# Raw rows for the first eight groups: gathers from x, transformed on TensorE, in one block with the preparation

### What does this kernel compute?

```python
h = (x @ W).reshape(N, 4, 24)                       # N = 6250, 96 columns
a_src = einsum('nhd,hd->nh', h, att_src)
a_dst = einsum('nhd,hd->nh', h, att_dst)
e = leaky_relu(a_src[src] + a_dst[dst], 0.2)        # one row per edge
e = exp(e - segment_max(e, dst)[dst])
out = segment_sum(e / segment_sum(e, dst)[dst] * h[src], dst) + gat_bias
z = x + out @ proj_W.T + proj_b
x = layernorm(x + ln_g * layernorm(z) + ln_b)
# second layer: K[src] * Q[dst] * E, exp, weighted sum of V[src], layer norm
```

### What was edited?

The first three blocks become one block in which each engine runs the three parts one after another, ordered by semaphores alone. GpSimd loads the source indices of the first eight groups by themselves and gathers the rows of x for them at once; TensorE turns these rows and multiplies them by W and the source vectors (100 columns), and ScalarE keeps the result in `got_x`, from which VectorE takes the first eight groups. GpSimd's gathers from T0 begin with group 8. The raw rows and `got_x` lie in the room of the second accumulator, which VectorE clears at the end of the first edge loop in place of GpSimd at the start. GpSimd's casts and ScalarE's copy of W go to VectorE, four edge tables share a room with `x1` and `own`, some loads change queues, and parameters are loaded after the stores of T0.

The core of the diff (moved indentation left out):

```diff
+    idx_0 = sb("idx_0", [P, RING, QUAD], I32)
+    edge_rows = lambda n: s.room_1[0:z.GP, n * 2 * GE:(n + 1) * 2 * GE].rearrange("t (k e) -> t k e", k=2)
+    dst_f, src_f, down, rel_f = (edge_rows(n) for n in range(4))
...
+        act.dma_start(idx_0[:, :, :], d.src[0:RING * GE].rearrange("(g p j) -> p g j", p=P, j=QUAD)).then_inc(idx_0_in, 16)
...
+        for g in range(RING + 1):
+            if g < RING:
+                turned(z.NXG + g, GE)
+            if g > 0:
+                act.wait_ge(h_done, z.NXG + g)
+                act.activation(s.got_x[:, g - 1, :, :].rearrange("p j c -> p (j c)"),
+                               ps_h[(z.NXG + g - 1) % PAR][:, 0:QUAD * ACC0], ACT.Copy).then_inc(s.x_kept, 1)
+            if g == RING // 2:
                 for k in range(2):
                     act.wait_ge(rel_made, k + 1)
...
+        def turn_raw(g):
+            lot = z.NXG + g
+            pe.wait_ge(s.gathered[g], 16 * QUAD)
+            pe.wait_ge(s.xt_copied, lot - PAR + 1)
+            for j in range(QUAD):
+                ins = pe.transpose(ps_x[lot % PAR][0:D, j * P:(j + 1) * P], s.raw_x[:, g, j, :], s.ident[:, :])
+            ins.then_inc(x_turned, 1)
+        def multiply_raw(g):
...
+            for j in range(QUAD):
+                ins = pe.matmul(ps_h[lot % PAR][:, j * ACC0:(j + 1) * ACC0], x_t[:, lot % PAR, j * P:(j + 1) * P],
+                                w_x[:, 0:ACC0], start=True, stop=True)
+            ins.then_inc(h_done, 1)
+        turn_raw(0)
+        for g in range(RING):
...
+            if g + 1 < RING:
+                turn_raw(g + 1)
+            multiply_raw(g)
...
 # GpSimd, first part
                 pool.memset(zero_rows[:, :], 0.0).then_inc(zero_set, 1)
-                pool.wait_ge(src_in, 16 * (len(spans) + 1))
-                for k in range(2):
-                    pool.tensor_copy(src_f[:, k, :], src_i[:, k, :]).then_inc(src_made, 1)
-                pool.wait_ge(dst_in, 16 * (len(spans) + 6))
-                pool.wait_ge(tail_in, 16)
-                for k in range(2):
-                    pool.tensor_copy(dst_f[:, k, :], dst_i[:, k, 0:GE]).then_inc(dst_made, 1)
-                pool.memset(s.acc[0][:, z.N:z.NPAD], 0.0).then_inc(ones_set, 1)
-                pool.memset(s.acc[1][:, :], 0.0).then_inc(ones_set, 1)
-                pool.wait_ge(ones_set, 5)
+        pool.wait_ge(idx_0_in, 16)
+        for g in range(RING):
+            for j in range(QUAD):
+                pool.indirect_dma_start(s.raw_x[:, g, j, :], None, d.x,
+                                        bass.IndirectOffsetOnAxis(ap=idx_0[:, g, j:j + 1], axis=0)).then_inc(s.gathered[g], 16)
...
 # GpSimd, first edge loop
+        pool.wait_ge(s.prep, 8)
+        pool.wait_ge(s.idx_copied, 2)
+        pool.wait_ge(s.mx_done, 1)
+        pool.wait_ge(s.t0_stored, 16 * s.t0_parts)
...
-                    for g in range(z.G):
-                        pool.wait_ge(msg_done, base + (g + 1))
+            for g in range(RING, z.G):
+                if g < 2 * RING:
+                    pool.wait_ge(s.x_kept, g - RING + 1)
+                pool.wait_ge(msg_done, base + (g + 1 if g >= 2 * RING else g - RING + 1))
...
 # VectorE, first edge loop
-                        dve.wait_ge(gathered[k % RING], rounds * 64 + 64)
+                early = isinstance(it, int) and it == 0
+                rows = s.got_x[:, k, :, :] if early else got[:, k, :, :]
+                if early:
+                    dve.wait_ge(s.x_kept, k + 1)
+                else:
+                    dve.wait_ge(gathered[k], p * ((z.NIT - 1) * 64) + it * 64 + 64)
...
                 dve.wait_ge(pass_set, 4)
+        dve.memset(s.acc[1][0:ACC1, :], 0.0).then_inc(s.ones_set, 1)
+        dve.wait_ge(s.ones_set, 5)
...
+            parts = [phase(nc, z, d, s, early) for phase in (first_phase, exact_max_phase, edge_phase0)]
+            with nc.Block(no_gpsimd_drain=True) as block:
+                @block.gpsimd
+                def _(pool):
+                    for part in parts:
+                        part[3](pool)
...
```

More of the change, by code:

```diff
@@ new lines, in scalar @@
+                                   rel_f[:, k, :].rearrange("t (p j) -> t j p", j=QUAD), ACT.Copy).then_inc(s.rel_16_made, 1)
+                act.wait_ge(s.rel_16_made, 2)
+                act.dma_start(d.REL.rearrange("(k t) e -> t k e", k=2), rel_16[:, :, :]).then_inc(s.rel_stored, 16)
+            if g in (RING // 2, RING - 2):
+                k = int(g == RING - 2)
+                act.wait_ge(s.rel_turned, k + 1)
+                act.activation(s.rel[:, k * z.GP:(k + 1) * z.GP, :].rearrange("p g j -> p j g"),
+                               ps_r[:, 0:QUAD * z.GP].rearrange("p (j g) -> p j g", j=QUAD),
+                               ACT.Copy).then_inc(s.rel_copied, 1)
@@ new lines, in tensor, with turn, multiply, lanes @@
+    def tensor(pe):
+        def turn(g):
+            if g >= PAR:
+                pe.wait_ge(s.xt_copied, g - PAR + 1)
+            pe.wait_ge(x_in[x_cut_of(g)], 16 * len(bands(NP)))
+            for j, b in enumerate(blocks_of(g)):
+                ins = pe.transpose(ps_x[g % PAR][0:D, j * NP:(j + 1) * NP], s.x_sb[0:NP, b, :], s.ident[0:NP, 0:NP])
+            ins.then_inc(x_turned, 1)
+        def multiply(g):
+            pe.wait_ge(s.xt_copied, g + 1)
+            if g >= PAR:
+                pe.wait_ge(s.h_copied, g - PAR + 1)
+            for j, b in enumerate(blocks_of(g)):
+                ins = pe.matmul(ps_h[g % PAR][0:NP, j * ROW0:(j + 1) * ROW0], x_t[:, g % PAR, j * NP:(j + 1) * NP],
+                                w_x[:, :], start=True, stop=True)
+            ins.then_inc(h_done, 1)
+        def lanes(out, rows, k, done):
+            for j in range(QUAD):
+                ins = pe.transpose(out[:, j * z.GP:(j + 1) * z.GP],
+                                   rows[:, k, :].rearrange("t (p j) -> t j p", j=QUAD)[:, j, :],
+                                   s.ident[0:z.GP, 0:z.GP])
+            ins.then_inc(done, 1)
+        pe.wait_ge(w_in, 16 * 2)
+        pe.transpose(ps_w[0:D, 0:D], w_raw[:, :], s.ident[0:D, 0:D]).then_inc(w_turned, 1)
+        turn(0)
+        pe.wait_ge(w_copied, 1)
+        pe.wait_ge(att_made, 2)
+        pe.matmul(ps_m[0:D, 0:2 * H0], w_t[:, :], attm[:, :, :].rearrange("p a h -> p (a h)"),
+                  start=True, stop=True).then_inc(comp_done, 1)
+        turn(1)
+        pe.wait_ge(w_x_made, 2)
+        for g in range(z.NXG):
+            if 1 < g + 1 < z.NXG:
+                turn(g + 1)
+            multiply(g)
+            if g == z.NXG // 2 - 1:
+                pe.wait_ge(src_made, 1)
+                lanes(ps_i, src_f, 0, idx_turned)
+                pe.wait_ge(s.idx_copied, 1)
+                pe.wait_ge(src_made, 2)
+                lanes(ps_i, src_f, 1, idx_turned)
+            if g == max(z.NXG - 3, 0):
+                pe.wait_ge(par_in, 16 * 3)
+                pe.transpose(ps_w[0:D, 0:D], pw_raw[:, :], s.ident[0:D, 0:D]).then_inc(w_turned, 1)
+        pe.wait_ge(w_copied, 2)
+        pe.matmul(ps_m[0:1, 0:D], gbias[:, :], s.w_proj[0:D, :], start=True, stop=True).then_inc(comp_done, 1)
+        pe.wait_ge(bias_made, 1)
+        pe.wait_ge(bad_made, 1)
+        pe.matmul(ps_m[:, 0:1], s.ones[0:z.GP, :], bad_1[:, :], start=True, stop=True).then_inc(counted, 1)
+        pe.wait_ge(ext_made, 1)
+        pe.wait_ge(sorted_set, 1)
+        pe.transpose(ps_m[0:2 * H0, 0:NP], ext[:, :], s.ident[0:NP, 0:NP]).then_inc(ext_turned, 1)
+        pe.wait_ge(base_made, 1)
+        for k in range(2):
+            ins = pe.matmul(ps_w[0:1, k * z.GP:(k + 1) * z.GP], base_f[:, k:k + 1], s.ident[0:z.GP, 0:z.GP],
+                            start=True, stop=True)
+        ins.then_inc(base_turned, 1)
+        pe.wait_ge(diag_made, 1)
+        pe.matmul(ps_m[:, 0:2 * H0], s.ones[0:2 * H0, :], ext_diag[:, :], start=True, stop=True).then_inc(s.ext_out, 1)
+        def turn_raw(g):
[4 more added lines that the diff above has]
+                ins = pe.transpose(ps_x[lot % PAR][0:D, j * P:(j + 1) * P], s.raw_x[:, g, j, :], s.ident[:, :])
+            ins.then_inc(x_turned, 1)
+        def multiply_raw(g):
+            lot = z.NXG + g
+            pe.wait_ge(s.xt_copied, lot + 1)
+            if g < PAR:
+                pe.wait_ge(s.h_copied, z.NXG)
+            else:
+                pe.wait_ge(s.x_kept, g - PAR + 1)
+            for j in range(QUAD):
+                ins = pe.matmul(ps_h[lot % PAR][:, j * ACC0:(j + 1) * ACC0], x_t[:, lot % PAR, j * P:(j + 1) * P],
+                                w_x[:, 0:ACC0], start=True, stop=True)
+            ins.then_inc(h_done, 1)
+        turn_raw(0)
+        for g in range(RING):
+            if g == RING // 2:
@@ L355, in _ @@
                 pe.wait_ge(rel_made, 1)
-                lanes(ps_r, rel_f, 0, rel_turned)
+                lanes(ps_r, rel_f, 0, s.rel_turned)
+            if g == RING - 2:
                 pe.wait_ge(rel_made, 2)
-                pe.wait_ge(rel_copied, 1)
```

(257 more changed lines are left out.)

1199 lines of the change are left out of this document (482 added, 717 removed).

### What did one profiled run look like?

The page is one execution under the profiler, slowest core; times in us unless marked ns, Lnnn a source line. Parts: engine busy times, 40 slices in busy tenths (PEclk is TensorE's granted clock), DMA queues, the critical chain, the costliest instruction groups (busy, mean ns, idle before and its releaser), DMA issues. The chain is left out here.

```text
span 2179.3 us, 36372 instructions
## 1 busy us (share of the span) xinstructions
PE 1476.6 (68%) x8119; PEld 1317.4 (60%) x8119; DVE 1406.6 (65%) x4269; ACT 554.4 (25%) x1600; POOL 1585.2 (73%) x1675
## 2 busy tenths in 40 slices
PE   4434444444444444444459999999999999999997
PEld 3433333433333333333348888888888888888886
DVE  4555565655555555555646777777777777777866
ACT  2212232232232222222321222222232232222222
POOL 2777777777777777777737777777777777777775
PEclk8555555555555555555555555555555555555555
DMA  5433333333333333333335556556555555555553
GB/s 128 84 68 78 75 74 80 74 73 79 75 72 81 73 73 80 74 77 76 67 97 150 150 149 152 149 149 152 149 149 150 146 151 150 149 151 150 149 152 81
DMA packets 231212, 241.81 MB, mean 111 GB/s; under 512 B 98233, under 2 KB 203993, under 8 KB 231161
## 3 DMA queue, kind: packets, MB, share of 16 engines
q0 software_dynamic: 66560, 126.20, 25.6%
q1 hardware_dynamic: 153544, 103.21, 18.9%
q10 hardware_dynamic: 11057, 11.87, 1.7%
HBM read 227.15 MB, written 13.96 MB: 111 GB/s over the span
## 5 line engine op out<-in xcount | busy, mean ns | idle before, releaser
L1048 POOL DMA_INDIRECT got<-T,idx x832 | 786.9, 946 | 280.7 <-issue 271.9
L712 POOL DMA_INDIRECT got<-T,idx x832 | 790.0, 949 | 275.5 <-issue 273.1
L827 PE MATMUL ps_acc<-hot,msg 128*100 128x40 f32 x1664 | 323.5, 370 | 569.3 <-DVE msg L928 569.3
L827 PEld LDWEIGHTS ps_acc<-hot,msg 128*100 128x100 f32 x1664 | 292.9, 281 | 588.2 <-DVE msg L928 588.2
L1137 PE MATMUL ps_e<-w_e,attr_t 97*128 97x96 f32 x1664 | 413.8, 430 | 10.4 <-DVE prod_e L1185 9.6
L1137 PEld LDWEIGHTS ps_e<-w_e,attr_t 97*128 97x128 f32 x1664 | 376.0, 331 | 23.1 <-issue 22.4
L1147 PE MATMUL ps_acc<-hot,msg 128*104 128x40 f32 x1664 | 322.4, 369 | 17.1 <-DVE msg L1215 12.2
L1147 PEld LDWEIGHTS ps_acc<-hot,msg 128*104 128x104 f32 x1664 | 308.8, 290 | 37.9 <-DVE msg L1215 37.5
L896 DVE TENSOR_TENSOR sc_a<-got,ps_dst 128x16 f32<-128x16 f32 x208 | 35.6, 171 | 341.3 <-DMA got<-T,idx 301.8
L1181 DVE TENSOR_TENSOR prod<-got,ps_dst 128x384 f32<-128x384 f32 x208 | 115.1, 553 | 210.3 <-DMA got<-T,idx 208.1
L1123 PE MATMUL ps_attr<-cst,attr 128*96 128x128 f32 x832 | 222.4, 423 | 12.6 <-DMA attr<-in_edge_attr_dram 12.6
(11 more groups left out here) (159 smaller groups left out, 1689.6 us busy)
## 6 DMA issues: line engine op xcount, KB each, us to landing
dst_b<-REL SPq DMA_DIRECT2D x416, 120.0 KB
attr<-in_edge_attr_dram SPq DMA_DIRECT2D x208, 192.0 KB
got<-T,idx POOLq DMA_INDIRECT x1664
T<-kv ACTq DMA_DIRECT2D x25, 187.5 KB
win<-QT SPq DMA_DIRECT2D x208, 22.5 KB
QT<-q_t ACTq DMA_DIRECT2D x25, 140.6 KB
win<-DT SPq DMA_DIRECT2D x208, 1.9 KB
out_dram<-y ACTq DMA_DIRECT2D x25, 93.8 KB
```

The costliest lines, as they stand in the source:

```text
L712: pool.indirect_dma_start(got[:, g % RING, j, :], None, d.T0, bass.IndirectOffsetOnAxis(ap=s.idx[:, g, j:j + 1], axis=0)).then_inc(gathere ...
L827: ins = pe.matmul(ps_acc[0:ACC0, 0:WIN], msg[:, n % PAR, j, :], hot[:, n % HOTS, j, :], start=(j == 0), stop=(j == QUAD - 1))
L1048: pool.indirect_dma_start(got[:, g % RING, j, :], None, d.T1, bass.IndirectOffsetOnAxis(ap=s.idx[:, g, j:j + 1], axis=0)).then_inc(gathere ...
```

### How fast was the old version?

| | |
|---|---|
| median of 3 runs | 2182.71 us (2179.84 to 2183.72) |
| profiled execution | 2181.16 us, its span 2179.3 us |
| first gather of the first edge loop | 50.00 us |
| first gather of the second edge loop | 1120.88 us |
| GpSimd, share of the span busy | 73% |
| VectorE / TensorE matmuls / ScalarE | 65% / 68% / 25% |

### What was predicted before the run?

GpSimd's gather issue was taken to bound the first edge loop, its length being the groups left after the prologue. 2182.7 - 39 for earlier gathers + 2 for the memset + 1 for a stall = 2147 us, range 2139 to 2160.

### Did it help?

Change in run time: -1.3%.

The kernel with the change takes 2152.86 us (median of 4 runs, 2151.26 to 2154.29) beside 2182.19 us for the kernel before: a ratio of 0.9866, 95% interval 0.9849 to 0.9883, so 29 us (25 to 33) faster. The profiled execution took 2154.29 us, the highest of the four; its span is 2151.6 us beside 2179.3.

The account below looks back on a forecast made before the run.

Parts of the forecast that it names:

- the main mechanism: First edge loop: 32 gathers read x during the preparation and leave GpSimd's line, group 8 starting at 51; gain 39 us.
- one term of the sum: The 1 us added to the forecast time for a GpSimd stall in the first edge loop.
- GpSimd's line of gathers sets the length of the first edge loop: First edge loop: GpSimd sets the pace, gather issues 790.0 us busy, about 5 us per group of four gathers.
- gathers done during the preparation come off it: Prologue: 32 raw gathers at about 8 to 48, so group 8 starts at 51 instead of 90; gain 39 us.
- a stall of at most a few us: Ahead of group 16, which reuses group 8's buffer and needs nine messages by about 91; 1 us in the sum.
- put that at 63 to 67 us: VectorE's compute in the first edge loop begins at 63 to 67 without barriers; 66 was needed to avoid a stall.
- a cost that I had counted as paid by the lost barriers: Prologue: lost barriers pay for casts on VectorE, raw transforms on TensorE and more DMA traffic; group 8 starts at 51.
- each message takes 2.8 us: First edge loop: VectorE's messages take 2.8 us each, so the nine needed before group 16 take 25 us.
- the closing memset on VectorE adds about 2 us: End of the first edge loop: clearing the second accumulator adds perhaps 2 us, as VectorE was idle 5.14 us there.

### Why the forecast held its range and missed inside it

The kernel was forecast at 2147 us and measured at 2152.86: the direction and the main mechanism were right, and one term of the sum was badly too small.

- That GpSimd's line of gathers sets the length of the first edge loop, and that gathers done during the preparation come off it: right. The first gather of group 8 moved from 90.08 to 47.00 us, 43 us where 39 were forecast; the first raw gather started at 4.36 us, not at about 8, and GpSimd met no gap between the raw gathers and those from T0. This is the main cause of the gain, and it was shown: with the three parts in one block but no raw gathers the kernel took 2179.57 us, 0.9993 of the kernel before, within its uncertainty. There group 8 started at 84.72, so the lost barriers and the other moves bring 5.4 of the 43 us and the raw gathers 37.7.
- That a stall of at most a few us would follow, put at 1 us: this step failed. GpSimd stood 14.2 us ahead of group 16, which goes into the buffer of group 8 and so needs VectorE's ninth message. I took the compute to begin with the first one-hot operation and put that at 63 to 67 us; it did come at 66.52. But in the kernel before the first score followed it by 1.7 us, and now by 11.3 us, because TensorE still had the own rows to turn. They were late since the raw transform, which with the tables of the edge windows takes 23 us on TensorE and ScalarE, stands ahead of the own scores in the order of both engines, a cost that I had counted as paid by the lost barriers. With the transform left out the first score came at 63.34 instead of 77.78, the wait was gone and the kernel took 2142.74 us; with all work kept, and the edge windows and the own scores moved ahead, it came at 69.44, the wait was 4.1 us, and the kernel took 2149.21 us. That last time is not clear of the change's, and TensorE's clock was higher there as well, so the transform is shown as the cause, but another order is not shown as the cure.
- What the stall did to the forecast: GpSimd's start of group 16 was put at about 92 us (8 groups from 51, and 1 us) and came at 100.82, right after the ninth message, which ended at 100.03 and not at the 88 to 92 that the forecast's figures give. Where GpSimd waits for that message, an earlier end of its gathers no longer counts: about 4 of the 14.2 us are the gathers' own lead over the forecast.
- That each message takes 2.8 us: a little too slow. From the first to the ninth they came 2.4 us apart, so the pace did not make the wait; the late start did.
- That the closing memset on VectorE adds about 2 us: 3.1 us were measured at the boundary.

By the trace: 43.1 us from the gathers, less 13.9 us of the stall, leaves 29.2 us at group 16. The memset takes 3.1; the second loop's first gather comes 26.4 us earlier (1094.48 for 1120.88), and the span ends 27.7 us shorter; the 1.3 us between these two lie in the second loop, and their cause stays open. A third of the lead of 43 us went to a new wait.

Moving the memset to GpSimd did not bring its 3.1 us back (2154.94 us): VectorE's tensor_scalar took 3.17 us under it instead of 0.17. The Trainium skill, "SBUF — State Buffer", section "Who interferes with whom", says that GpSimd shares one pair of ports with VectorE, and that tensor_scalar in a two-port mode and a GpSimd instruction block each other for the whole length of the one that came first. The trace agrees: the operation ended 0.03 us after the memset, and the two before it, which are no tensor_scalar, kept their 0.17 us; no row shows in which mode it ran. The kernel before shows the like: under GpSimd's memset (22.54 to 27.91 us) VectorE's cast of 104x2 took 1.58 us and ended at 27.92, and with the change, where no memset runs beside it, the same cast took 0.16.

```profile
26.34 1.58 DVE L400 CAST first_f<-first_i 104x2 f32<-104x2 int32 x1
```

The same row of the kernel with the change:

```profile
23.71 0.16 DVE L431 CAST first_f<-first_i 104x2 f32<-104x2 int32 x1
```

### What carries over to other kernels?

When work is taken off the engine that sets the pace, ask what that engine will wait for next: here the buffers ran out eight groups on, and the message that frees the first of them depends on a chain that the change itself had pushed back. Look for the first result of the consumer, not for its first instruction. In an engine's fixed order, work needed late should stand behind the work that opens the critical chain, even when its data is there early. The runs show that the transform's place ahead of the critical chain cost time; that moving it behind pays was not separated here from the clock.

### What did the runs show that I had not expected?

TensorE's clock differed between two orders of the same work: that of the change, and one with the edge windows and the nodes' own scores ahead of most of the raw transform. Stretches of four us: us, busy us (instructions) of PE, PEld, DVE, ACT, POOL, then the granted clock, DMA share, GB/s; the kernel with the change:

```profile
32.00:36.00 4.00, 2.18 (x19) 1.75 (x17) 2.90 (x8) 0.51 (x2) 3.04 (x4) 1.00 0.63 171
36.00:40.00 4.00, 3.64 (x17) 2.72 (x17) 3.20 (x16) 0.73 (x2) 3.13 (x3) 0.56 0.83 215
40.00:44.00 4.00, 4.00 (x21) 3.97 (x21) 2.47 (x7) 1.54 (x3) 2.90 (x4) 0.50 0.43 81
44.00:48.00 4.00, 4.00 (x21) 3.94 (x21) 1.77 (x7) 2.00 (x4) 3.21 (x3) 0.50 0.43 74
48.00:52.00 4.00, 3.83 (x26) 3.55 (x25) 0.00 (x0) 2.73 (x4) 2.84 (x4) 0.73 0.63 68
```

and the one with the own scores ahead:

```profile
40.00:44.00 4.00, 1.19 (x7) 0.98 (x7) 2.12 (x11) 2.49 (x3) 3.09 (x4) 0.50 0.59 158
44.00:48.00 4.00, 4.00 (x26) 3.66 (x23) 3.55 (x10) 2.73 (x5) 1.40 (x2) 0.65 0.45 73
48.00:52.00 4.00, 4.00 (x38) 3.91 (x37) 2.50 (x1) 3.37 (x9) 2.68 (x3) 1.00 0.63 62
52.00:56.00 4.00, 4.00 (x38) 4.00 (x37) 2.65 (x1) 2.94 (x6) 2.98 (x4) 1.00 0.60 73
```

With the change the raw groups begin at the lower level (0.50, 1.2 GHz), after a stretch in which TensorE was busy 2.18 of 4 us, and the clock stays there from 40 to 48 us although TensorE is busy all of that time; the groups start 2.5 us apart. In the other order the clock was at the lower level too, after less activity (1.19 of 4 us), but rose within 44 to 48 us; most raw groups run at the full level (2.4 GHz), 1.3 us apart, by the starts of their transposes. Why it rose sooner there stays open.

So the 8.3 us by which the first score moved are not the order's alone. The own rows' transposes on TensorE began 8.0 us earlier (58.61 for 66.66). Of this 3.7 us are the shorter idle time ahead of them (2.42 for 6.12), since the exponentials and VectorE's product were done behind the raw groups: that is the order. The other 4.4 us are an earlier end of the raw groups (56.18 for 60.55), though they began 5.9 us later (43.80 for 37.88). At 2.5 us apart, eight groups from 43.80 would by an estimate from these rows have ended near 64, and the first score would have come about as late as with the change. How the other order does at the same clock was not tried.
